# Rounding through 16-bit floats, wider transposes and moved loads in an eight-core attention + ternary FFN layer

## What was changed

- Rounding (P0b and P2b): ScalarE adds 1536 instead of 256; VectorE casts the result to float16, where the spacing between 1024 and 2048 is 1, so that the cast rounds to the nearest integer; a second pass takes 1536 off and writes bf16. Two passes take the place of three.
- P2b's transposes: four pieces go into one PSUM bank of 512 columns, and one VectorE copy empties the bank.
- Start: the first two x tiles are loaded first; the 16 loads of w_dkv become two through a new 16 KB buffer; the loads of w_ukv move behind P0b, and the barrier behind them goes.
- Before P2a: its activations and its first gate and up weights are loaded when the output projection is done, beside the last sums of absolute weights, instead of behind two barriers.
- Final sum: the load of the attention output goes from SyncE's queue to GpSimd's.

```diff
--- before.py
+++ after.py
...
+    wdst = AT("wdst", [128, FD, 256], F32, offset=SB0 + 92 * KB)
...
-        for fc in range(FD):
-            buf = xt0 if fc % 2 == 0 else xt1
-            wt(SY, "mV", max(0, cnt["mV"] - 1))
-            dd = dinc(SY.dma_start(out=buf[:, 0:512], in_=wdkv_d[fc * 128:(fc + 1) * 128, :]),
-                      "x0" if fc % 2 == 0 else "x1")
-            wt(V, "x0" if fc % 2 == 0 else "x1", dd)
-            inc(V.tensor_copy(out=wdkv[:, fc, :], in_=buf[:, 0:512]), V)
+        pre_dd = [dinc(SY.dma_start(out=xt0[:], in_=xk_d[0:128, :]), "x0"),
+                  dinc(SY.dma_start(out=xt1[:], in_=xk_d[128:256, :]), "x1")]
+        for h2 in range(2):
+            sem = "w0" if h2 == 0 else "w1"
+            if h2 == 1:
+                wt(SY, "mV", cnt["mV"])
+            dd = dinc(SY.dma_start(
+                out=wdst[:],
+                in_=wdkv_d[:, h2 * 256:(h2 + 1) * 256].rearrange("(f p) c -> p f c", p=128)), sem)
+            wt(V, sem, dd)
+            inc(V.tensor_copy(out=wdkv[:, :, h2 * 256:(h2 + 1) * 256], in_=wdst[:]), V)
         maybe_stop("WDKV")
-        for cc in range(KVCD):
-            for h2 in range(2):
-                buf = xt0 if h2 == 0 else xt1
-                wt(SY, "mV", max(0, cnt["mV"] - 1))
-                dd = dinc(SY.dma_start(out=buf[:], in_=wukv_d[cc * 128:(cc + 1) * 128, h2 * D:(h2 + 1) * D]),
-                          "x0" if h2 == 0 else "x1")
-                wt(V, "x0" if h2 == 0 else "x1", dd)
-                inc(V.tensor_copy(out=wukv[:, cc, h2 * D:(h2 + 1) * D], in_=buf[:]), V)
-        barrier()
 
...
             if it >= 2:
                 wt(SY, "mS", xn_sm[it - 2])
-            dd = dinc(SY.dma_start(out=buf[:], in_=xk_d[it * 128:(it + 1) * 128, :]),
-                      "x0" if it % 2 == 0 else "x1")
+                dd = dinc(SY.dma_start(out=buf[:], in_=xk_d[it * 128:(it + 1) * 128, :]),
+                          "x0" if it % 2 == 0 else "x1")
+            else:
+                dd = pre_dd[it]
             wt(S, "x0" if it % 2 == 0 else "x1", dd)
...
             a = S.activation(out=qu_u[:], in_=xnof[:, it % 2, :], func=AF.Identity,
-                             scale=scq[:, it:it + 1], bias=CB)
+                             scale=scq[:, it:it + 1], bias=F16B)
             sm2 = inc(a, S)
             wt(V, "mS", sm2)
-            inc(V.tensor_copy(out=qu_c[:], in_=qu_u[:]), V)
-            inc(V.scalar_tensor_tensor(out=qu_g[:], in0=qu_c[:], scalar=0.5,
-                                       in1=qu_u[:], op0=ALU.add, op1=ALU.is_le), V)
-            xq_vm[it] = inc(V.scalar_tensor_tensor(out=xqt[:, it, :], in0=qu_c[:], scalar=-CB,
-                                                   in1=qu_g[:], op0=ALU.add, op1=ALU.add), V)
+            inc(V.tensor_copy(out=qu_h[:], in_=qu_u[:]), V)
+            xq_vm[it] = inc(V.tensor_scalar(out=xqt[:, it, :], in0=qu_h[:], scalar1=-F16B,
+                                            scalar2=None, op0=ALU.add), V)
...
         maybe_stop('P0b')
+        for cc in range(KVCD):
+            for h2 in range(2):
+                buf = xt0 if h2 == 0 else xt1
+                wt(SY, "mV", max(0, cnt["mV"] - 1))
+                dd = dinc(SY.dma_start(out=buf[:], in_=wukv_d[cc * 128:(cc + 1) * 128, h2 * D:(h2 + 1) * D]),
+                          "x0" if h2 == 0 else "x1")
+                wt(V, "x0" if h2 == 0 else "x1", dd)
+                inc(V.tensor_copy(out=wukv[:, cc, h2 * D:(h2 + 1) * D], in_=buf[:]), V)
...
+        wt(SY, "mT", cnt["mT"])
+        wt(SY, "mV", wcast_done[0])
+        wt(SY, "mV", wcast_done[1])
+        gsrc = wg_d.rearrange("(fc p) (hc c) -> fc p hc c", p=128, c=512)
+        usrc = wu_d.rearrange("(fc p) (hc c) -> fc p hc c", p=128, c=512)
+        p2a_xq = dinc(SY.dma_start(out=xqfm[:], in_=xqs_d.rearrange("f p c -> p f c")), "c0")
+        p2a_g0 = dinc(SY.dma_start(out=gsq[:, 0, :, :],
+                                   in_=gsrc[0:4, :, 0, :].rearrange("f p c -> p f c")), "w0")
+        p2a_u0 = dinc(SY.dma_start(out=usq[:, 0, :, :],
+                                   in_=usrc[0:4, :, 0, :].rearrange("f p c -> p f c")), "x0")
         wt(G, "mT", cnt["mT"])
         pump_scale(10 ** 9, bufs=(pt0, pt1), on_s=True)
...
         maybe_stop('SCL')
-        dd = dinc(SY.dma_start(out=xqfm[:], in_=xqs_d.rearrange("f p c -> p f c")), "c0")
-        wt(T, "c0", dd)
-        gsrc = wg_d.rearrange("(fc p) (hc c) -> fc p hc c", p=128, c=512)
-        usrc = wu_d.rearrange("(fc p) (hc c) -> fc p hc c", p=128, c=512)
+        wt(T, "c0", p2a_xq)
...
+                if hc == 0 and q == 0:
+                    ddg, ddu = p2a_g0, p2a_u0
+                else:
...
                 a = S.activation(out=q2_u[:], in_=hbuf[:, sl], func=AF.Identity,
-                                 scale=auxs[:, 9:10], bias=CB)
+                                 scale=auxs[:, 9:10], bias=F16B)
                 sm = inc(a, S)
                 act_q[qt] = sm
                 s_last[tb] = sm
                 wt(V, "mS", sm)
-                inc(V.tensor_copy(out=q2_c[:], in_=q2_u[:]), V)
-                inc(V.scalar_tensor_tensor(out=q2_g[:], in0=q2_c[:], scalar=0.5,
-                                           in1=q2_u[:], op0=ALU.add, op1=ALU.is_le), V)
-                vm = inc(V.scalar_tensor_tensor(out=hqtm[:], in0=q2_c[:], scalar=-CB,
-                                                in1=q2_g[:], op0=ALU.add, op1=ALU.add), V)
+                inc(V.tensor_copy(out=q2_h[:], in_=q2_u[:]), V)
+                vm = inc(V.tensor_scalar(out=hqtm[:], in0=q2_h[:], scalar1=-F16B,
+                                         scalar2=None, op0=ALU.add), V)
                 wt(T, "mV", vm)
-                for i2 in range(FD):
-                    b = 4 + (i2 % 4)
+                for i4 in range(4):
+                    b = 4 + i4
                     wt(T, "mV", tb_ev[b])
-                    mm = T.matmul(out=bank(b)[:, 0:128],
-                                  lhsT=hqtm[:, i2 * 128:(i2 + 1) * 128],
-                                  rhs=identb[:], start=True, stop=True)
+                    for sl4 in range(4):
+                        i2 = i4 * 4 + sl4
+                        mm = T.matmul(out=bank(b)[:, sl4 * 128:(sl4 + 1) * 128],
+                                      lhsT=hqtm[:, i2 * 128:(i2 + 1) * 128],
+                                      rhs=identb[:], start=True, stop=True)
                     tm = inc(mm, T)
                     wt(V, "mT", tm)
-                    ev = V.tensor_copy(out=hqfm[:, qt * FD + i2, tb * 128:(tb + 1) * 128],
-                                       in_=bank(b)[:, 0:128])
+                    ev = V.tensor_copy(
+                        out=hqfm[:, qt * FD + i4 * 4:qt * FD + i4 * 4 + 4, tb * 128:(tb + 1) * 128],
+                        in_=bank(b)[:].rearrange("p (f c) -> p f c", c=128))
                     tb_ev[b] = inc(ev, V)
                 wt(S, "mV", vm)
...
-        ao_dd = dinc(SY.dma_start(out=aofm[:], in_=aos_d.rearrange("f p c -> p f c")), "c0")
-        wt(T, "c0", ao_dd)
+        ao_dd = dinc(G.dma_start(out=aofm[:], in_=aos_d.rearrange("f p c -> p f c")), "g2")
+        wt(T, "g2", ao_dd)
```

More of the change, by code:

```diff
@@ L9 @@
 BF16 = mybir.dt.bfloat16
+F16 = mybir.dt.float16
 I32 = mybir.dt.int32
@@ L29 @@
 CB = 256.0
+F16B = 1536.0
 EPS = 1e-5
@@ L96, in build_nc @@
     nc.const_aps.register(F32, EXPB, cpool.ap()[:, 2:3])
+    nc.const_aps.register(F32, F16B, cpool.ap()[:, 3:4])
     ckv = AT("ckv", [128, KVCD, NK], BF16, offset=SB0 + 8 * KB)
@@ L111, in build_nc @@
     qu_u = AT("qu_u", [128, D], F32, offset=SB0 + 164 * KB)
-    qu_c = AT("qu_c", [128, D], I32, offset=SB0 + 172 * KB)
+    qu_h = AT("qu_h", [128, D], F16, offset=SB0 + 172 * KB)
     qu_g = AT("qu_g", [128, D], F32, offset=SB0 + 180 * KB)
@@ L136, in build_nc @@
     hbuf = AT("hbuf", [128, FF], F32, offset=SB0 + 168 * KB)
-    q2_c = AT("q2_c", [128, D], I32, offset=SB0 + 8 * KB)
-    q2_g = AT("q2_g", [128, D], F32, offset=SB0 + 16 * KB)
+    q2_h = AT("q2_h", [128, D], F16, offset=SB0 + 8 * KB)
     q2_u = AT("q2_u", [128, D], F32, offset=SB0 + 28 * KB)
@@ L290, in emit @@
         inc(V.memset(cpool[:, 2:3], EXPB), V)
+        inc(V.memset(cpool[:, 3:4], F16B), V)
         inc(V.memset(onesf[:], 1.0), V)
@@ L802, in emit @@
                 usem = "x0" if gi == 0 else "x1"
[L803 to L810, removed]
+                if hc == 0 and q == 0:
+                    ddg, ddu = p2a_g0, p2a_u0
+                else:
+                    if sq_done.get(("g", gi)):
+                        wt(SY, "mV", sq_done[("g", gi)])
+                    ddg = dinc(SY.dma_start(out=gsq[:, gi, :, :],
+                                            in_=gsrc[4 * q:4 * q + 4, :, hc, :].rearrange("f p c -> p f c")), gsem)
+                    if sq_done.get(("u", gi)):
+                        wt(SY, "mV", sq_done[("u", gi)])
+                    ddu = dinc(SY.dma_start(out=usq[:, gi, :, :],
```

(1 more changed line is left out.)

## What the kernel has to compute

```python
def _weight_quant(w):
    scale = jnp.clip(jnp.mean(jnp.abs(w)), EPS, None)
    wq = jnp.clip(jnp.round(w / scale), -1.0, 1.0) * scale
    return wq                                 # in value
def _act_quant(x):
    scale = 127.0 / jnp.clip(jnp.max(jnp.abs(x), axis=-1, keepdims=True), EPS, None)
    return jnp.clip(jnp.round(x * scale), -128.0, 127.0) / scale
def _bitlinear(x, w):
    return jnp.einsum('...i,oi->...o', _act_quant(x), _weight_quant(w))

xn = _layernorm(x)                            # x: (2, 4096, 2048) float32
q  = xn @ w_dq.T @ w_uq.T                     # 2048 -> 1536 -> 2048, 16 heads of 128
kv = xn @ w_dkv.T @ w_ukv.T                   # 2048 -> 512 -> 4096
attn = softmax(causal(q k^T / sqrt(128))) v;  a = attn @ w_out.T
f  = _bitlinear(silu(_bitlinear(xn, w_gate)) * _bitlinear(xn, w_up), w_down)   # 8192 wide
y  = x + a + f
```

## Where the time went without the edit

| what | value |
|---|---|
| median of three runs | 5977.41 us |
| profiled execution, its time | 5974.78 us |
| span of the profiled core (core 2, the slowest) | 5973.2 us |
| spans of the eight cores | 5866.9 to 5973.2 us |
| PE / DVE / ACT busy | 57% / 39% / 18% |
| chain that ended last: PE / DVE / issue / DMA / ACT | 45% / 21% / 15% / 11% / 7% |

### Its profile

How to read it: one execution, slowest core, us unless ns; L and a number is a source line. 1 busy time by engine, 2 the same in 40 slices (tenths; PEclk the granted TensorE clock), 3 DMA queues, 4 the chain that set the end, 5 groups by cost and what they waited for, 6 DMA issues and landing times.

```text
span 5973.2 us, 47076 instructions; the slowest of 8 cores (5866.9 to 5973.2 us)
## 1 busy us (share of the span) xinstructions
PE 3390.0 (57%) x13124; PEld 1235.2 (21%) x13124; DVE 2325.4 (39%) x3435; ACT 1099.7 (18%) x1101; POOL 128.5 (2%) x196
## 2 busy tenths in 40 slices
PE   1444422566565565565564657778877522268883
PEld 0111111221111111111111223333333211123332
DVE  3444445222222212122121244444455466644444
ACT  2333333232322322322322010000000011100000
POOL 0000000000000000000000000000000000000000
PEclk9666655887776777687676978999989755589996
DMA  5323211672202202102113453334444212134434
GB/s 166 113 99 113 99 50 57 210 239 87 86 1 87 86 1 87 68 20 87 43 44 112 129 190 127 123 125 141 141 141 141 106 64 71 43 99 113 113 111 157
DMA packets 344000, 610.21 MB, mean 102 GB/s; under 512 B 10754, under 2 KB 224258, under 8 KB 306178
## 3 DMA queue, kind: packets, MB, share of 16 engines
q1 hardware_dynamic: 310786, 403.27, 21.0%
q0 software_dynamic: 32768, 201.34, 10.0%
HBM read 554.24 MB, written 50.33 MB: 101 GB/s over the span
## 4 chain that ended last, share of the span: by engine, by line
PE 45%; DVE 21%; issue 15%; DMA 11%; ACT 7%; DVEq 1%; SPq 0%; ACTq 0%; POOL 0%; POOLq 0%
PE psp L963 6%; PE psp L595 4%; PE psb L634 4%; PE psb L854 3%; PE psb L638 3%; PE psp L854 3%; PE psp L686 3%; PE psp L674 3%; DMA xt<-wdT 2%; PE psb L838 2%; PE psp L838 2%; DVE tgq L819 2%; DMA dslab<-wdT 2%; ACT xntb L341 2%; DVE hstg L863 2%
## 5 line engine op out<-in xcount | busy, mean ns | idle before, releaser
L963 PE MATMUL psp<-hqfm,tdq 128*128 128x512 bf16 x2048 | 487.0, 399 | 118.4 <-DVE tdq L950 107.3
L838 PE MATMUL psb<-tgq,xqfm 128*128 128x512 bf16 x1024 | 290.1, 397 | 250.1 <-DVE tgq L819 242.7
L358 PE MATMUL psp<-identb,xntb 128*128 128x128 bf16 x352 | 93.0, 264 | 565.9 <-ACT xntb L341 334.3
L602 ACT ACTIVATE ptile<-psp 128x1024 bf16<-128x1024 f32 x288 | 294.7, 1023 | 618.8 <-PE psp L595 617.6
L622 DVE TENSOR_TENSOR ptile<-ptile,masksb 128x512 bf16<-128x512 bf16 x64 | 27.2, 425 | 821.4 <-ACT ptile L602 821.4
L674 PE MATMUL psp<-ckv,wukv 128*128 128x512 bf16 x576 | 164.9, 412 | 284.9 <-issue 189.1
L595 PE MATMUL psp<-qfm,kg 128*128 128x512 bf16 x576 | 237.7, 505 | 147.0 <-issue 74.7
L838 PE MATMUL psp<-tgq,xqfm 128*128 128x512 bf16 x1024 | 289.2, 400 | 9.6
L854 PE MATMUL psb<-tuq,xqfm 128*128 128x512 bf16 x1024 | 272.9, 379 | 27.3 <-ACT hg L844 13.7
L963 PEld LDWEIGHTS psp<-hqfm,tdq 128*128 128x128 bf16 x2048 | 203.9, 102 | 401.3 <-issue 194.6
L634 PE MATMUL psb<-ptile,onesb 128*64 128x512 bf16 x576 | 230.1, 491 | 95.0 <-PE psp L595 68.9
(11 more groups left out here) (157 smaller groups left out, 4348.5 us busy)
## 6 DMA issues: line engine op xcount, KB each, us to landing
gsq<-wgT SPq DMA_DIRECT2D x64, 1024.0 KB, 6.2
usq<-wuT SPq DMA_DIRECT2D x64, 1024.0 KB, 5.4
dslab<-wdT SPq DMA_DIRECT2D x128, 512.0 KB, 4.1
xt<-xk SPq DMA_DIRECT2D x36, 1024.0 KB, 5.0
pa<-wgT POOLq DMA_DIRECT2D x36, 1024.0 KB, 5.7
hs<-hstg POOLq DMA_DIRECT2D x16, 2048.0 KB, 9.7
hbuf<-hs SPq DMA_DIRECT2D x32, 1024.0 KB, 4.9
xt<-wdT POOLq DMA_DIRECT2D x28, 1024.0 KB, 6.2
```

The costliest lines, as they stand in the source:

```text
L602: a = S.activation(out=ptile[:, pb, :, :].rearrange("p h c -> p (h c)"), in_=bank2(sp), func=AF.Exp, scale=SCALE, bias=EXPB)
L838: mm = T.matmul(out=bank(tb), lhsT=xqfm[:, fc, tb * 128:(tb + 1) * 128], rhs=tg[:, fc, :], start=(fc == 0), stop=(fc == FD - 1))
L963: mm = T.matmul(out=bank(bp + nh), lhsT=tdq[:, hcc, :], rhs=hqfm[:, hcc, nh * 512:(nh + 1) * 512], start=(hcc == 0), stop=(hcc == 63))
```

## Forecast, written ahead of the run

P2b was taken as bound by VectorE's in-order chain. Savings of 255 us there, 28 in P0b, about 12 at the start, perhaps 15 before P2a and 0 to 4 at the final load make about 310: 5665 us, between 5615 and 5725.

## Measured

Faster: a run takes 5.3% less time than it did.

The changed kernel takes 5668.66 us (median of ten runs, 5627.87 to 5734.56) against 5969.49 us before (ten runs): 300 us or 5% less by the medians. The ratio of the two is put at 0.947, with a 95% interval of 0.944 to 0.950.

A forecast was written before the change was run, and what follows sets the result against it.

The forecast's parts named there:

- 255 us less in P2b: P2b: thirty-two quarters of a row tile, each falling from about 15 to some 7 us, save 8 us each, about 255 us.
- P2b is one serial chain: P2b: 516 us, bound by VectorE's chain, in order, with TensorE's answers in between; a quarter takes about 15 us, 32 times.
- The rounding: P2b: a 1.23 us cast and a second pass replace compare and sum of 2.29 us each, 3.3 to 3.9 us less.
- the pass that had no row: Rounding's second pass, from 16-bit input: estimated at 0.7 to 1.3 us, the nearest profile row being 1.29 us from f32.
- The transposes: P2b, each quarter: four copies of 512 columns at 0.69 us each, with gaps and start about 3.8 us instead of 8.3.
- The way in which it could have ended slower: P2b's reload bounds it, nothing is won there, and the moved 35 us come unhidden: about 6010 us; slower, chance 0.01.
- the start, P0b and the moved w_ukv loads: Start and P0b: 28 us from P0b's tiles, about 12 at the start; 35 us of w_ukv loads paid again behind P0b.
- P0b's rounding: P0b: eight tiles save 3.5 us each, 28 us.
- an earlier x tile and fewer w_dkv loads: Start of the kernel: what remains once the w_ukv loads are paid again behind P0b, about 12 us less.
- the gain before P2a: Before P2a: VectorE idled 20.9 us for weights; early loads, sharing DMA engines with the last sums, give perhaps 15 us.
- the load of the attention output for the final sum: Final sum: moving this load to GpSimd's queue gives 0 to 4 us.

## Review

### Why the prediction was right

The main cause of the result is P2b, which fell from 513.0 to 240.4 us in the medians of the eight cores, because each round of VectorE's serial chain, a quarter of a row tile, fell from 14.97 to 6.42 us: 272.6 of the 318 us that the stages lost together. The forecast was 5665 us for the kernel, with 255 us less in P2b; 5668.66 was measured, 300 us less by the medians.

- That P2b is one serial chain of VectorE, ScalarE's start and TensorE's answers, in which every shortened piece counts 32 times, held. With the float16 rounding alone P2b took 387.0 us, with the wide transposes alone 368.0; the two gains, 126 and 145 us, add up to the whole. The forecast's own terms give 7.8 to 8.4 us less a quarter, and it took 8; measured, it is 8.55, which is the 18 us that P2b gave beyond the forecast.
- The rounding was forecast at 3.3 to 3.9 us less per quarter, with 0.7 to 1.3 us for the pass that had no row. It took 0.69 us from float16, against 1.29 us for a pass of the same operation and size from f32, and the rounding gave 126/32 = 3.9 us. The Trainium skill, VectorE: DVE Perf Modes, section on the perf-mode tier table, gives 693 ns for tensor_scalar over 2048 bf16 elements in SBUF and 1227 ns for fp32. The trace agrees on the first, with 694 ns from float16, and its 1286 ns from f32 is a little longer.
- The transposes were forecast at some 3.8 us instead of 8.3; measured, it is 3.97 us from the first transpose to the end of the last copy. Two engines had nearly the same pace before: TensorE started a piece every 0.52 us, since it waited for its own result and for the emptied bank at each, and VectorE, which waited for TensorE at each, copied one every 0.46 where pieces lay ready. That is why half the edit does little. With the float16 rounding in and neither half, P2b took 387.0 us; with wide copies and TensorE's wait after every piece 355.9, with grouped transposes and narrow copies 341.5, with both 240.4.
- The way in which it could have ended slower, the reload of P2b's rows as the next limit, did not come: P2b ran at a DMA share of 0.41 and 144 GB/s on core 4, while the stretch ahead of the final sum reached a share of 0.90 and 305 GB/s there, and of ScalarE's 32 passes in P2b on that core only the first was ended by the reload in its wait, the others by VectorE.
- For the start, P0b and the moved w_ukv loads together the forecast was 40 us less; it is 41.4 (40.3 at the start and 1.1 in P0b with the w_ukv loads). P0b's rounding gave 4.05 us for each of eight tiles, 32 us for a forecast of 28, and the w_ukv loads, now behind P0b, took 31 back. That leaves 9 us for a forecast of 12 from an earlier x tile and fewer w_dkv loads. The x tile gave 13 (VectorE waited 13.02 us for it and ScalarE's passes over it before); the w_dkv loads gave nothing, since w_dkv was ready at 42.7 us instead of 39.0 on core 4. No run took these two apart.
- Two small terms were too good, and the first is the gain before P2a: 15 us were forecast from loading early, and it is 7 to 8. The early loads hide 18 us, but the blocks of the last sums, loaded at the same time, land in 10.3 us instead of 6.4, and the sums end some 11 us later: with the loads put back behind the barriers the whole stretch took 230.1 us against 223.0.
- The second is the load of the attention output for the final sum, moved from SyncE's queue to GpSimd's: it was forecast to give 0 to 4 us, and it costs 5.6. On a queue of its own the 4 MB that TensorE waits for share the DMA engines with 2 MB of x tiles that nobody needs yet, and take 20.8 us from issue to use instead of 13.7; 6.3 MB moved in that time. With the load back on SyncE's queue, ahead of the x tiles, P2c up to the first transposes of the final sum took 615.7 us against 621.8. The Trainium skill, DMA: Bandwidth & Descriptors, section "Issuing engines are not separate DMA queues", says that DMAs started by the scalar, sync or gpsimd engine run on the same 16 DMA engines and interleave. These two runs agree, with the numbers just given.

Both misses are one and the same step: a load that starts earlier or elsewhere was priced too low, while something more urgent was being loaded. Before P2a the forecast took 6 us off for sharing the DMA engines, where some 11 were lost; for the final load it took off nothing. The misses are some 8 and 8 us, and P2b's 18 us more than forecast made up for them. So the mechanism was right, but that the total came within 4 us is partly luck: errors of both signs cancelled, and the runs of the changed kernel alone spread over 107 us.

### What to carry to other kernels

Price a serial stage by one round of its chain times the rounds, and look at each link for a second engine with almost the same pace: here the transposes needed fewer waits on TensorE and fewer copies on VectorE at once, 147 us together, against 45 us for grouped transposes alone and 31 for wide copies alone. Where a pass has a 16-bit source and result, look for a row of that form before pricing it by an f32 one (0.69 against 1.29 us here). Before moving a load to another queue or forward, ask what is loading at that time and which of the two is waited for: on SyncE's queue the urgent 4 MB came first and took 13.7 us to use, and on a second queue, beside the other loads, 20.8.

### What was not expected of the hardware

Waits between small transposes took as long as the transposes (a piece is busy for 0.26 us, with 0.26 idle behind it), and a wait for a bank that had been emptied before seems to have a price too. With a wait for its own result and one for an emptied bank at every piece, TensorE transposed one 128x128 piece every 0.52 us; with its own wait alone, every 0.41 us (0.44 with one wait for a bank in four pieces); with one of each for four pieces, four took 0.84 us (4643.15 to 4643.99 on core 4). The 0.11 us between 0.41 and 0.52 come with the wait for the bank and with the change of bank at once, and no run parts these two. All of it was at a granted clock of 0.50, the lower of TensorE's two levels (1.2 GHz).
